# The order of three loads on SyncE in a gated delta attention: the next tile's columns and numbers ahead of the rows of x

**Profiler page.** The page is one execution under the profiler, slowest core; times in us unless marked ns, Lnnn a source line. Parts: engine busy times, 40 slices in busy tenths (PEclk is TensorE's granted clock), DMA queues, the critical chain, the costliest instruction groups (busy, mean ns, idle before and its releaser), DMA issues. The chain is left out here.

```text
span 2700.9 us, 93774 instructions
## 1 busy us (share of the span) xinstructions
PE 2285.4 (85%) x36541; PEld 1664.2 (62%) x36542; DVE 1915.6 (71%) x3898; ACT 1349.6 (50%) x3652; POOL 1133.3 (42%) x1143
## 2 busy tenths in 40 slices
PE   4643999999968989888898988889898888989877
PEld 4542999999844655656465565646556464655646
DVE  6663222222238888888888888888888878888884
ACT  0001444444345566665556666565665556566553
POOL 3773444444432615344261533426243352624333
PEclk9997999999988989999899999999999999999998
DMA  5673222222210010000101001010000101000010
GB/s 167 199 259 122 72 74 70 73 73 70 70 46 27 12 34 22 24 25 21 42 12 34 22 24 34 12 42 21 25 22 25 42 3 43 22 24 22 24 34 10
DMA packets 105644, 135.05 MB, mean 50 GB/s; under 512 B 39360, under 2 KB 78816, under 8 KB 105056
## 3 DMA queue, kind: packets, MB, share of 16 engines
q0 software_dynamic: 23552, 61.38, 7.4%
q1 hardware_dynamic: 62448, 40.55, 5.6%
q10 hardware_dynamic: 19312, 28.33, 3.0%
HBM read 76.18 MB, written 54.00 MB: 48 GB/s over the span
## 5 line engine op out<-in xcount | busy, mean ns | idle before, releaser
L990 PE MATMUL att_psA<-att_xt,att_wqkv 128*128 128x512 f32 x880 | 448.3, 647 | 63.9 <-DMA att_xt<-xn_cols 47.3
L1449 DVE SCALAR_TENSOR_TENSOR att_cv<-att_psA,att_cw,att_cv 128x500 f32<-128x500 f32 (+2 forms) x660 | 477.2, 739 | 6.5
L1777 POOL TENSOR_TENSOR att_Sd<-att_S,att_mst 128x1024 f32<-128x1024 f32 x128 | 243.4, 1902 | 506.5 <-DVE att_S L1563 506.5
L990 PEld LDWEIGHTS att_psA<-att_xt,att_wqkv 128*128 128x128 f32 x880 | 167.9, 205 | 250.3 <-issue 184.2
L1113 PE MATMUL att_psS<-att_W,att_ktok 128*128 128x128 f32 x2048 | 260.8, 281 | 33.7 <-ACT att_W L1341 27.2
L1113 PEld LDWEIGHTS att_psS<-att_W,att_ktok 128*128 128x128 f32 x2048 | 241.8, 193 | 49.7 <-ACT att_W L1341 32.3
L734 PE MATMUL moe_psHT<-moe_xT,moe_w1s 128*128 128x128 f32 x2176 | 268.7, 277 | 0.0
L1764 POOL TENSOR_TENSOR att_qg<-tri_q,att_mst 128x512 f32<-128x512 f32 x32 | 35.6, 1113 | 539.9 <-DMA att_mst<-token_stats 531.3
L744 PE MATMUL moe_psY<-moe_w,moe_hT 128*128 x1088 | 259.2, 382 | 0.0
L734 PEld LDWEIGHTS moe_psHT<-moe_xT,moe_w1s 128*128 128x128 f32 x2176 | 257.2, 194 | 0.2
L675 ACT ACTIVATE moe_hT<-moe_psHT,moe_b1T 128x128 f32<-128x128 f32 x544 | 155.5, 369 | 202.3 <-PE moe_psHT L734 202.3
(11 more groups left out here) (248 smaller groups left out, 4377.5 us busy)
## 6 DMA issues: line engine op xcount, KB each, us to landing
expert_out<-moe_y POOLq DMA_DIRECT2D x136, 128.0 KB, 2.0
route_x_in<-in_L_attn_x_dram SPq DMA_DIRECT2D x64, 128.0 KB
xn_rows<-route_xn ACTq DMA_DIRECT2D x16, 512.0 KB, 3.7
xn_cols<-route_xnT ACTq DMA_DIRECT2D x16, 512.0 KB, 3.8
moe_w<-in_L_ffn_W_dram ACTq DMA_DIRECT2D x2, 4096.0 KB, 24.1
att_xt<-xn_cols SPq DMA_DIRECT2D x16, 512.0 KB, 4.6
att_xr<-in_L_attn_x_dram SPq DMA_DIRECT2D x64, 128.0 KB, 2.9
out_dram<-att_xr SPq DMA_DIRECT2D x256, 32.0 KB
```

The lines of the kernel that those rows point to most:

```text
L990: last = MM(pair_bank(m, j)[:, h, :], wqkv[:, c, (2 * j + h) * P:(2 * j + h + 1) * P], xt[:, c, :], start=(c == 0), stop=(c == DC - 1))
L1449: last = V.scalar_tensor_tensor(out=late, in0=by_lane(pair_bank(m, j)[:, h, :])[:, :, 0:LT - d], scalar=cw[:, 2 * j + h, TAPS - 1 - d:TAPS ...
L1777: G.tensor_tensor(new, old, bc(mst[:, par, c, 4 + 2 * two:6 + 2 * two, :], 3, DV), op=ALU.mult).then_inc(s["sd_done" if two else "sd_half" ...
```

**Old kernel.**

| what | value |
|---|---|
| median of 3 runs | 2699.21 us |
| profiled execution, its own time | 2702.62 us |
| span of its profile | 2700.9 us |
| TensorE matmul busy | 2285.4 us (85%) |
| VectorE busy | 1915.6 us (71%) |
| ScalarE busy | 1349.6 us (50%) |
| GpSimd busy | 1133.3 us (42%) |
| mean granted TensorE clock | 0.959 |
| columns, issue to landing, median | 4.6 us |
| rows, issue to landing, median | 2.9 us |

**Task.**

```python
xn = _layernorm(x)
# attention
q = short_conv(xn @ Wq, conv_q); k = short_conv(xn @ Wk, conv_k); v = short_conv(xn @ Wv, conv_v)
beta = sigmoid(xn @ Wb); g = -exp(A_log) * softplus(xn @ Wa + dt_bias)
def step(S, inp):
    q_t, k_t, v_t, g_t, b_t = inp
    S = S * jnp.exp(g_t)[..., None, None]
    u = (v_t - jnp.einsum('bhk,bhkv->bhv', k_t, S)) * b_t[..., None]
    S = S + jnp.einsum('bhk,bhv->bhkv', k_t, u)
    return (S, jnp.einsum('bhk,bhkv->bhv', q_t, S))
o = rmsnorm(o) * norm_w * silu(xn @ Wg)
# output: x, attention, experts
x = x + o.reshape(Bx, Tx, H * DV) @ Wo + experts(xn)
```

**Change tried.** SyncE issues the load of the next tile's columns and of its numbers before the four loads of the rows of x, in place of behind them. No transfer, wait or size is altered.

```diff
             def scan(m, par, f):
-                load_rows(m)
                 if f is not None:
                     load_columns(f)
                     load_stats(f, 1 - par)
+                load_rows(m)
                 for c in range(GROUP) if f is None else (2, 3, 0, 1):
                     store(m, c)
```

**After the run.** Run time stayed within half a per cent, down by 0.2%.

The changed kernel took 2694.24 us (median of 20 runs, 2688.62 to 2698.08) beside 2698.89 us of the kernel before (20 runs): a ratio of 0.998, 95% interval 0.9972 to 0.9988. That is 4.7 us, or 0.17%. The forecast was 2675 us with a range of 2657 to 2695 us: the time lies just inside the range, but the gain is a fifth of the one forecast. The two profiled executions differ by more, 2700.9 and 2692.9 us; 1.7 us of these 8.0 us lie ahead of the attention stage (its first column load is issued at 778.84 and at 777.19 us), where nothing was changed, and 2.2 us in the first tile with its turn.

The account below looks back on a forecast made before the run. VectorE was taken to set the attention's pace, running dry at each turn. Gains between 1.2 and 2.8 us a turn (at most 39 us), likeliest 1.8, or 25 us in all, gave 2675 us, range 2657 to 2695 us.

Parts of the forecast that it names:

- The first half of the forecast mechanism: At each tile turn, taking out 4.8 us lets the columns land before TensorE asks; the rows come hardly later.
- 1.8 us a turn: Likeliest gain at each of 14 turns, between 1.2 and 2.8 us, 25 us in all; the first turn gains nothing.
- I had counted the clock: At the first projection of a turn, eight matmuls take 4.42 instead of 5.93 us, 1.5 us faster.
- The feared price: At each turn TensorE stands longer with nothing releasing it while the columns move, 4.13 against 1.99 us, 2.1 us more.
- The feared outcome: At turns, transfers in flight delay TensorE's instructions 4.1 us against 3.3 us gained; about 2710 us; slower by over 0.3%: 0.05.

**Why the prediction was right in its direction and wrong in its size.**

The words used here: a turn is the passage from one tile of 512 tokens to the next; the inversion is VectorE's row-by-row elimination, which ends with att_Y; the solve is TensorE's product with att_Y; the state products are the matmuls behind the solve, and the state sum is VectorE's first operation that reads them; qg is a product that GpSimd computes once the numbers (decays and betas) have landed. Times of a turn are us after the end of the last gate product that reads the old columns, means of 14 turns.

**The first half of the forecast mechanism came in.** It was said that the columns would land before TensorE asks for them. They are issued 1.2 us after the last gate in the mean in place of 5.7 us, and TensorE's waits of 34.8 us for them in 14 turns are gone. It was said that the rows would hardly be later and would be in time; VectorE's first use of them shows no wait in the changed kernel.

**The term "1.8 us a turn" was met at the point where I read it, and that point was the wrong one.** The sum was taken at VectorE's first operation on the new projection, because the profile puts its idle time there (39.6 us in the attention before the change). That operation does come 1.73 us earlier in the mean of 14 turns. That this meets the 1.8 is in part luck: the wait in front of it fell by 2.2 us a turn, and about 0.5 us went not to TensorE's own stands, as reckoned, but to an inversion that had become longer. I let the gain at this one operation stand for the turn as a whole. The step that failed is the unspoken one behind it: that nothing else lies close behind on the way to the next tile. VectorE soon waits for something else, the first state products. The state sum comes 0.67 us earlier in place of 1.73: the solve starts 1.65 us earlier, but the state products take 2.87 us in place of 2.05. At the next tile's last gate 0.33 us a tile are left, with an uncertainty of about 0.5 us, since tiles of one trace scatter; what takes the step from 0.67 to 0.33, if it is real, was not found. The changed kernel was 4.7 us faster by the medians (2694.24 against 2698.89 us).

**The main cause is that TensorE now arrives at the solve ahead of VectorE's inversion, stands there, and loses its clock.** Before, the projection ended at 16.47 us after the last gate and the inversion at 13.64; TensorE went straight from one to the other. Now the projection ends at 13.14 us and the inversion at 14.18. In 10 of 14 turns the solve starts when the inversion is done, so only about 2 us of the 3.3 us that the projection gained could be used. In 7 of these turns TensorE had stood 1.27 to 5.09 us, and the state products behind the solve took 3.44 to 3.78 us where they had taken 2.05 in all 14 turns before the change, at a granted clock of 0.50 to 0.56 in place of 1.00 (0.50 is 1.2 of 2.4 GHz). In those 7 turns VectorE's state sum starts at 20.96 us in the mean, in the 3 turns with an on-time projection and no slow products at 18.85 us, and before the change at 21.11 us: seven turns gained 0.15 us each, three gained 2.3 us. In the other 4 turns the projection came late (ended at 16.06 to 16.31 us), behind longer stands with no releaser in the profile; there the products took 2.05 us, and these turns gained 0.4 us. Over the 14 turns the longer products cost 0.82 us a turn, some 11 us of the 20 that the forecast is off. That the clock does it was shown by added matmuls that keep TensorE busy before the solve: the products took 2.05 us in all 15 turns, and 3.78 us in the last tile of the same run, which had no added matmuls; in the turns with an early projection the state sum came 1.9 to 2.4 us earlier although the solve itself was later (the kernel as a whole took 2725.32 us, because in the other turns the 4.48 us of added matmuls held the solve back).

The Trainium skill, in "TensorE: Matmul & The Clock Gate", section "What's actually happening", puts it that "activity releases the throttle" and names the two levels of 1.2 and 2.4 GHz. The trace agrees: 0.50 behind the stand, 1.00 where the added matmuls ran.

I had counted the clock, but as a gain only: a projection that takes 4.42 in place of 5.93 us. It became that (4.51 us in the mean of the 14 turns, against 5.95). What I missed is that the same stand, moved behind the projection, makes the next matmuls slow, and those are the ones VectorE waits for. The trace of the kernel before held this price in its last tile, which has no projection ahead of the solve: TensorE stands 5.94 us there for the inversion, then the solve takes 1.93 us and the state products 3.77 us, against 1.10 and 2.05 us in the turns.

**A second loss came with the numbers, which the prediction did not weigh.** Loaded early, they let GpSimd start its product qg at 6.38 us after the gate in place of 11.08, inside VectorE's inversion. In every turn one inversion operation of about 0.35 us became 1.0 to 1.2 us, where before the change only 5 of 15 turns had an inversion longer by about 0.8 us. The mean end of the inversion, which now sets the solve in 10 of 14 turns, went from 13.64 to 14.18 us. With qg held until the inversion has ended, the changed kernel took 2683.78 us, a ratio of 0.9936 (0.9911 to 0.996) in place of 0.998, and a tile 0.83 us less. Not all of this may be charged to the change. The same hold in the kernel before gave 0.9974 (0.9961 to 0.9987), which I cannot explain from its trace, so that the change with qg held is worth about 10 us, and without it about 5. These intervals leave the size of the difference open; that the operations meet, and that each meeting costs about 0.8 us of VectorE, is read in each turn.

The Trainium skill, in "SBUF — State Buffer", section "Who interferes with whom", says that a VectorE instruction with two inputs in SBUF contends with a GpSimd instruction that reads SBUF. The trace agrees: the inversion's operation took 1.06 us beside a qg of 1.13 us, and none was long once qg was held.

**The feared price was small.** The prediction set against the gain that TensorE would stand longer for its own instructions behind the moved transfer, up to 2.1 us a turn more. Those stands, between the gate and the solve, sum to 3.79 us a turn, against 3.42, so the term measured 0.4 us. It had been read too high: the 4.13 us of the first turn, which is that turn's whole, were set against 1.99 us at the last turn, where a second stand follows that was left out:

```profile
2511.84 0.85 PE L1015 MATMUL att_psB<-att_sq,att_sel 128*32 128x128 f32 x9 [1.17 <-issue]
```

With it the difference is 1.0 us (4.13 against 1.99 + 1.17) and not 2.1. The feared outcome, that such stands would make the changed kernel the slower one, did not come about, though stands of 4.8 to 6.4 us in sum took most of the gain in 4 turns.

**Not settled:** what TensorE's stands with no releaser are, why qg held late speeds up the kernel before, and how much of the 12 us between the changed kernel and its version with qg held is the meeting. Holding the projection back (2693.26 us) left TensorE standing in 7 turns and so told nothing about the clock.

**What to carry to other kernels.**

When a wait is taken away, look for the event that comes second at each place where two chains join, not only where the waiting engine resumes: here the other chain, the inversion, ended only 2.8 us before the projection (13.64 against 16.47 us after the last gate), and a wait that ends more than that much sooner only moves the stand to that place. Do not take the total of one wait row as what its removal is worth: here the row fell by 30 us and the kernel by 5. Ask then what TensorE does right behind the moved stand, because matmuls behind it can take nearly twice the time (2.05 to 3.78 us). And when small loads travel along with a large one, find out what each of them sets off on a "free" engine, and what that runs beside.

**What the runs showed of the hardware that was not expected.**

- In the changed kernel a stand of TensorE of 1.27 us was followed by state products of 3.58 us (2.05 at the full clock), and with qg held one of 1.07 us by 3.29 us, while with qg held one of 1.13 us and with the projection held one of 1.60 us left them at 2.05. The length of the one stand before them does not decide it alone.
- TensorE stood with nothing that releases it among the query products and norms in every turn, before the change (3.42 us a turn in sum) and after it (3.79 us), 0.9 to 4.9 us at a time, always in the same stretch of the program.
- The ten added f32 matmuls of 128x256 show as 20 records, two for each, and took 4.48 us at a granted clock of 1.00, 0.45 us each. The eight records of the first projection, which the prediction called eight matmuls, are likewise four matmuls in the program (two halves of the outputs, two of the channels).
